# Loading self attention's first query and key tiles inside the projection stage

**Trace summary.** The page is one execution under the profiler, slowest core; times in us unless marked ns, Lnnn a source line. Parts: engine busy times, 40 slices in busy tenths (PEclk is TensorE's granted clock), DMA queues, the critical chain, the costliest instruction groups (busy, mean ns, idle before and its releaser), DMA issues. The chain is left out here.

```text
span 2833.4 us, 39987 instructions
## 1 busy us (share of the span) xinstructions
PE 2710.7 (96%) x12704; PEld 1795.0 (63%) x12704; DVE 1606.8 (57%) x3852; ACT 1237.7 (44%) x2624; POOL 408.7 (14%) x494
## 2 busy tenths in 40 slices
PE   7999969999999999999999989889989999999998
PEld 6788844444444444444444478667768888888887
DVE  5554357777778777777777388467643222122211
ACT  2322113555555555555555534388843223332232
POOL 4000012000000000000000322088547000000000
PEclk9999978999999999999999999999999999999999
DMA  7656563222222222222222388455431000000000
GB/s 220 225 182 208 179 152 84 68 68 68 68 69 69 69 69 67 57 63 61 62 61 53 103 221 252 174 172 179 142 127 42 30 30 30 22 9 30 30 16 15
DMA packets 137813, 272.39 MB, mean 96 GB/s; under 512 B 24773, under 2 KB 54725, under 8 KB 132362
## 3 DMA queue, kind: packets, MB, share of 16 engines
q1 hardware_dynamic: 132394, 254.57, 31.2%
q0 software_dynamic: 5216, 15.33, 1.9%
HBM read 175.44 MB, written 99.98 MB: 97 GB/s over the span
## 5 line engine op out<-in xcount | busy, mean ns | idle before, releaser
L1157 ACT ACTIVATE sa_pr<-sa_st 128x512 f32<-128x512 f32 (+3 forms) x1280 | 610.4, 532 | 557.6 <-DVE sa_st L1220 318.1
L1125 PE MATMUL sa_ov<-sa_pr,sa_v 128*33 128x512 f32 (+3 forms) x2560 | 533.8, 538 | 0.0
L1206 DVE TENSOR_REDUCE sa_part<-sa_mp 128x1 f32<-128x512 f32 (+3 forms) x768 | 411.0, 581 | 113.0 <-PE sa_mp L1106 113.0
L1116 PE MATMUL sa_st<-sa_q,sa_k 97*128 97x512 f32 (+3 forms) x1280 | 440.6, 413 | 16.2 <-ACT sa_pr L1157 12.8
L1116 PEld LDWEIGHTS sa_st<-sa_q,sa_k 97*128 97x128 f32 x1280 | 216.4, 189 | 316.4 <-ACT sa_pr L1157 209.7
L1106 PE MATMUL sa_mp<-sa_k,sa_q 96*128 96x512 f32 (+3 forms) x1280 | 372.7, 385 | 26.2 <-DVE sa_mp L1184 20.0
L1858 PE MATMUL ff_o<-ff_w,ca_q 128*128 128x512 f32 x1536 | 373.4, 392 | 3.8 <-DVE ca_q L1911 3.8
L1203 DVE CUSTOM_DVE_ANT_0 sa_mp<-sa_mp,sa_ub 128x512 f32<-128x512 f32 (+3 forms) x512 | 317.2, 662 | 77.5 <-PE sa_mp L1106 66.7
L147 PE MATMUL ff_f<-ff_ln_hi,ff_w 128*128 128x512 f32 x1024 | 337.2, 390 | 2.9 <-DVE ff_ln_lo L272 2.9
L1858 PEld LDWEIGHTS ff_o<-ff_w,ca_q 128*128 128x128 f32 x1536 | 285.7, 188 | 65.6 <-DVE ca_q L1911 3.7
L1911 DVE TENSOR_TENSOR ca_q<-ca_v,ca_q 128x512 fp32r<-128x512 f32 x128 | 97.7, 763 | 379.9 <-ACT ca_q L1894 379.9
(11 more groups left out here) (198 smaller groups left out, 3302.0 us busy)
## 6 DMA issues: line engine op xcount, KB each, us to landing
sa_q<-scratch_q SPq DMA_DIRECT2D x96, 256.0 KB, 7.9
sa_k<-scratch_k SPq DMA_DIRECT2D x96, 256.0 KB, 8.7
scratch_q<-qkv_qst SPq DMA_DIRECT2D x32, 512.0 KB, 7.0
scratch_k<-qkv_qst SPq DMA_DIRECT2D x32, 512.0 KB, 5.7
scratch_q<-sao_qst SPq DMA_DIRECT2D x32, 512.0 KB, 4.5
ca_q<-scratch_q SPq DMA_DIRECT2D x32, 512.0 KB, 4.3
scratch_v<-qkv_vst SPq DMA_DIRECT2D x8, 1056.0 KB, 5.2
sa_v<-scratch_v SPq DMA_DIRECT2D x16, 528.0 KB, 12.8
```

Of the source, the lines that this page charges most:

```text
L1116: pe.matmul(st[bank(u, h)][:, 0:w], ks[n.par][:, h, kb * P:(kb + 1) * P], qs[n.par][:, h, g * GW + c0:(g + 1) * GW], start=True, stop=True ...
L1125: last = pe.matmul(ov[64 * h:64 * h + VW, c0:GW], vs[n.par][:, kb, h, :], pr[:, u % 4, h, 0:GW - c0], start=(u in opens), stop=(u in ends))
L1157: act.activation(pr[:, u % 4, h, 0:w], st[bank(u, h)][:, 0:w], ACT.Exp, scale=SCALE).then_inc(s["exp"], 1)
L1206: dve.tensor_reduce(to, tile, AX_X, ALU.max).then_inc(s["red"], 1)
```

**Timings so far.**

| what | value |
|---|---|
| median of 3 runs | 2832.87 us |
| profiled execution | 2835.19 us, span 2833.4 us |
| TensorE matmul busy | 2710.7 us, 96% |
| VectorE busy | 1606.8 us, 57% |
| ScalarE busy | 1237.7 us, 44% |
| GpSimd busy | 408.7 us, 14% |
| granted TensorE clock, mean | 0.982 |
| DMA, whole span | 96 GB/s mean |
| DMA from 330 to 425 us | 158 GB/s mean |
| last output store issued | at 2827.09 us |

**Reference program.**

```python
x = src; x = x + _mha(_ln(x), _ln(x), enc..., eb)           # encoder, 77 tokens
h = _ln(x); memory = x + relu(h @ enc_ff1_w.T + b1) @ enc_ff2_w.T + b2
sb = _rel_bias(dec_rel_self, Tt, Tt) + causal[None]
yn = _ln(y, dec_n1_s, dec_n1_b)
y = y + _mha(yn, yn, dec_sa_in_w, dec_sa_in_b, dec_sa_out_w, dec_sa_out_b, sb)   # q, k, v; softmax; values; output
y = y + _mha(_ln(y), memory, dec_ca..., cb)
y = y + relu(_ln(y) @ dec_ff1_w.T + b1) @ dec_ff2_w.T + b2
```

**Patch.**

- A new class `Pair` holds the first query tile, the first key tile and the two value tiles of self attention for the length of the whole program. In `project` their memory serves as the normalised tokens of even groups (key tile), the staging ring of all groups but the last (query tile) and the values' staging of odd groups (value tiles). The last group's queries and keys are staged where the tokens `x` were.
- In the last group's first four blocks SyncE issues the 12 loads of the first pair's queries and keys.
- The stage no longer waits for the odd groups' values stores, the last group's among them; self attention waits for them on a semaphore that lives on, just before it loads the first values.
- Of the fills before self attention's first matmul, VectorE does three, the first one the only one that the matmul waits for; GpSimd does the others, the first key tile's row of ones in the last projection group. The matmuls of the first scores wait for all of them.
- Semaphores of `Pair` are cleared in a closing block of their own at the end of the program. Tiles of later stages (cross attention, output, feed-forward) move into the kept tiles; their waits stay as they are.

```diff
+FIRST_LOADS = [[(half, j, to) for half, j, to in itertools.product(range(2), range(3), range(2))][3 * m:3 * m + 3]
+               for m in range(4)]
...
-        qst = k.sb("qkv_qst", [P, 4, 2, GW], F32R)
-        vst = k.sb("qkv_vst", [P, 2, NPAIR, TT, 2, VW])
+        qst = [t.rearrange("p (n l t) -> p n l t", n=4, l=2)
+               for t in (pair.flat_q, x[:].rearrange("p s i f -> p (s i f)").bitcast(F32R))]
+        qst = [qst[g == NG - 1] for g in range(NG)]
+        vst = [k.sb("qkv_vst", [P, NPAIR, TT, 2, VW])[:],
+               pair.v[:].rearrange("p (a k h e) -> p a k h e", a=NPAIR, k=TT, h=2)]
...
-        norm = Norm(k, "ln1", lncols, ident)
+        norm = Norm(k, "ln1", lncols, ident, split=[(pair.half(0, False), pair.half(1, False))])
...
+            def load_first(m):
+                if m == 0:
+                    sp.wait_ge(norm.s["normed"], TT * NG)
+                    for n in range(4):
+                        sp.wait_ge(s[f"q{n}"], 16 * (2 * NG - 2))
+                for half, j, to in FIRST_LOADS[m]:
+                    pair.load(sp, dr, to, slice(0, 2 * HD), 0, HALVES[half], j, (pair.q, pair.k), pair.s[("in0", "rest0")[half]])
...
+                    if i == NG - 1 and m < len(FIRST_LOADS):
+                        load_first(m)
...
-            for n in range(2):
-                sp.wait_ge(s[f"v{n}"], 16 * NG // 2)
+            sp.wait_ge(s["v0"], 16 * NG // 2)
...
             split.run(pool)
+            pool.wait_ge(s["mm"], NM * (NG - 1))
+            pool.memset(raw(pair.k[3 * HD:QK]), 1.0).then_inc(pair.s["ones"], 1)
...
+class Pair:
+    def __init__(self, k):
+        self.q = k.sb("sa_q0", [P, 2, T], F32R)
+        self.k = k.sb("sa_k0", [P, 2, T], F32R)
+        self.v = k.sb("sa_v", [P, 2 * KB * 2 * VW])
+        self.s = k.sems("sa", "in0 in1 rest0 rest1 ub0 ub1 ones stored")
...
+    def load(self, sp, dr, to, pair, b, half, j, dst, sem):
+        src, parts, tile = ((dr["qk"][0], Q_PARTS, dst[0]), (dr["qk"][1], K_PARTS, dst[1]))[to]
+        tok = slice(b * T + half.start, b * T + half.stop)
+        rows = src[parts[j], pair, tok].rearrange("(h d) t -> d h t", d=HD)
+        sp.dma_start(raw(tile[j * HD:(j + 1) * HD, :, half]), rows).then_inc(sem, 16)
...
-            def load(n):
+            def load(n, ahead=False):
...
+                if not ahead:
+                    for done, half in zip((s[f"in{to}"], s[f"rest{to}"]), HALVES):
+                        for j in range(3):
+                            for of in range(2):
+                                pair.load(sp, dr, of, heads_of.cols(2 * HD), b, half, j, (qs[to], ks[to]), done)
+                else:
+                    sp.wait_ge(s["stored"], 16 * NG // 2)
...
-            load(Step(0, 0, UNROLL))
-            sp.wait_ge(s["init"], inits)
+            load(Step(0, 0, UNROLL), ahead=True)
...
-            pool.wait_ge(s["in0"], 16 * 7)
+            pool.memset(raw(ks[1][3 * HD:QK]), 1.0).then_inc(s["ones"], 1)
+            pool.wait_ge(s["ones"], 2)
+            pool.memset(ub[1][:, :, 0:2 * P], 0.0).then_inc(s["ones"], 1)
+            pool.wait_ge(s["ones"], 3)
             weights.run(pool)
...
-            pe.wait_ge(s["init"], inits)
+            pe.wait_ge(s["init"], 1)
             for a in range(OPENING_STEPS):
                 max_step(Step(0, 0, UNROLL), a)
+            pe.wait_ge(s["init"], inits)
+            pe.wait_ge(s["ones"], 3)
...
-            for t in ks:
-                dve.memset(raw(t[3 * HD:QK]), 1.0).then_inc(s["init"], 1)
+            dve.memset(mp[0][:], 0.0).then_inc(s["init"], 1)
             dve.memset(part[:], NEG).then_inc(s["init"], 1)
-            for t in ub:
-                dve.memset(t[:, :, 0:2 * P], 0.0).then_inc(s["init"], 1)
-            dve.memset(ov[:], 0.0).then_inc(s["init"], 1)
-            dve.memset(mp[0][:], 0.0).then_inc(s["init"], 1)
-            dve.wait_ge(s["init"], inits)
+            dve.memset(ub[0][:, :, 0:2 * P], 0.0).then_inc(s["init"], 1)
+            dve.wait_ge(s["init"], inits - 1)
...
                 if a == 0:
                     waits(dve, s["max"], GB * n)
+                    landed(dve, n, "ub", 1)
...
     with k:
+        k.sems_live_here()
         ident = k.sb("ident", [P, P])
+        pair = Pair(k)
```

**Forecast.** TensorE was taken to set the span nearly everywhere (96% busy), except for a 20.0 us rest at the seam. First reduction 13.3 us earlier, at most 1 from the clock, about 1.5 lost at the end: 13 less, 2820.0 us, range 2815 to 2826.

**After the run.** The edit hardly moved the run time (-0.37%).

The changed kernel takes 2823.14 us (median of 7 runs, 2820.0 to 2827.99) against 2833.63 us before (7 runs, 2831.19 to 2836.4): ratio 0.9963, 95% interval 0.9953 to 0.9973, so 10.5 us less. The profiled execution, 2827.99 us, is the slowest of the seven, with a span of 2826.2 us, 7.2 us under that of before.

What follows compares the result with a forecast made beforehand.

Steps and rivals of the forecast that it cites:

- the sum of 13 us: Whole program: 13.3 us from an earlier first reduction, at most 1 from the clock, against about 1.5 for a closing stage.
- Three things in a line: Seam of projection and self attention: values' store, stage end with first loads, and VectorE's fills hold TensorE idle 20.0 us.
- The second pair's loads: Self attention: the second pair of heads still waits for its loads, which move with the rest; no size given.
- First reduction, forecast at 392.5: Start of self attention: VectorE's first reduction at about 392.5 instead of 405.8, 13.3 us less.
- Self attention was expected to begin 4.8 us earlier: End of projection: without the wait for the store, the stage ends about 4.8 us earlier, near 388.6.
- the bias tile was to queue behind the values' store: Start of self attention: bias tile, 3.0 us on an empty queue, lands near 390.6 behind the rest of the store.
- The closing stage, forecast at 1.5 us: Program's end: one more closing stage for the tiles' own semaphores costs about 1.5 us by estimate.
- The clock, forecast at a gain of at most 1 us: Opening of self attention: a shorter rest may lift TensorE's halved clock, worth 1 us at most.
- The feared contention: Last projection group: 7 MB at 158 GB/s take 44 us, TensorE stalls, time unchanged at 2833; unlikely, 0.04 within 0.2%.

**Why the prediction was right, and which terms were off.**

The forecast was 2820.0 us with a range of 2815 to 2826; the kernel took 2823.14 us, and 2823.7 in a second set. Direction and mechanism were right; the sum of 13 us was 1 to 2.5 us too large against the 12.0 and 10.5 us measured, and some of its terms were right only together. Below, the lead is how much earlier the same instruction starts than in the trace of the kernel before.

**The main cause.** TensorE rested 19.95 us between projection and self attention, and rests 5.21 now. The first row-maximum reduction leads the kernel before by 14.8 us. Two parts make nearly all of it:

- The end of the stage no longer waits for the values' store: from the store's issue to the next stage's first load 7.48 us became 3.18, 4.3 us less. With the wait alone put back it was 7.35 again, and the kernel took 2828.9 us instead of 2823.7.
- From that first load to the first reduction 12.39 us became 2.93, 9.5 us less, and this needs the early tiles and the short fills together (short: VectorE's two longest fills are GpSimd's now, and TensorE waits for one fill only). With the tiles alone loaded late it was 12.02 us (2831.55 us in all), with the long fills alone put back 12.50 (2830.33), with both put back 12.51 (2830.04).

The rest, 1.1 us, is a projection that ended earlier already, which the forecast did not have. All traces of kernels made from the changed one show 0.9 to 1.4 us there, against a single trace of before; its cause was not tested.

**Three things in a line.** The prediction said that store, stage end and fills stand in a line, with the tiles arriving just before the last fill ends. That is what the runs show, with a sharper reading: fills and tile loads stand side by side, and taking away either alone is worth 0.5 us or less. The second pair's loads did move with the rest, from 444.05 to 431.11 us.

**The long fills.** In the kernel before, two of VectorE's seven fills write ones to one partition of 4096 elements, and from the end of the first to the end of the second it is 4.28 us. The Trainium skill, "VectorE: DVE Perf Modes", section on zero memsets issued as uint32, says that a memset takes one cycle per element; at the 0.96 GHz that the page gives, 4096 elements are 4.27 us by estimate. The trace agrees in this spacing, and for the last fill, 1024 elements, too: its end comes 1.08 us after the end of the fill before, against 1.07 us by the same estimate. The fills' own records are shorter, 3.47 and 0.91 us, with idle time shown ahead of them.

**First reduction, forecast at 392.5, measured at 390.98.** Two steps were off. Self attention was expected to begin 4.8 us earlier, at 388.6. It began at 388.05, but the store's part of that is only 4.3 us, and the projection that ended 1.1 us early made up for the difference, which is luck. And the bias tile was to queue behind the values' store, which is the step that failed: it let VectorE start 2.93 us after its issue, and 2.87 with the queue empty, so the store's remainder cost it nothing. The values themselves must wait for that store: it was issued at 384.87, landed 4.8 us later, and their load went out at 389.69. The Trainium skill, "DMA: Bandwidth & Descriptors", section on two DMAs through the same engine, says that the order an author has is the completion semaphore. No run here tried without it.

**What the sum left out.** The change put VectorE's fill of the values' bank `sa_ov` between its last row-maximum reduction ahead of the first scores and those scores, and TensorE waits 1.50 us for it; the lead drops from 14.8 to 13.2 us. With that fill moved into VectorE's wait for the bias tile the scores started at 406.15 instead of 407.72 and the lead stayed at 14.7. This term was missing. The sum of 13 nevertheless matched the lead at the first scores, since the first reduction had been forecast 1.5 us too late, which made up for it: that agreement is luck.

**The closing stage, forecast at 1.5 us.** The forecast's 1.5 us had no row behind it. The lead at the last output store's issue was 7.8 us and at the span's end 7.2, and 9.8 and 9.2 in a second trace of the same kernel: the stage costs 0.6 us.

**The clock, forecast at a gain of at most 1 us.** It gave none. The granted clock fell to 0.50 (1.2 GHz) inside the rest of 5.2 us, 2.6 us after the last projection matmul had ended, and came back to 1.00 (2.4 GHz) near 420.5 us, 31 us after the first self-attention matmul; in the kernel before it came back near 434.5, 29 us after. The Trainium skill, "TensorE: Matmul & The Clock Gate", section on what is actually happening, says that activity releases the throttle. The trace agrees in the order of events: TensorE had been busy 5.80 of 6 us, from 415 to 421, when the clock rose. It stayed at 0.50 from 393 to 405 us, where TensorE was busy 10.49 of 12 us and VectorE, with 11.37, was the busier. Later the clock took something back. The changed kernel's first trace lost 3.2 us of its lead between ScalarE's first two copies of finished values (428 to 460 us), at a clock of 0.53 where the kernel before had 1.00; a second trace of the same kernel lost 1.0 us there at 0.73, and the kernel with the fill of `sa_ov` moved lost nothing at 1.00. So this loss varies from run to run. That the clock is its cause is read from the traces; no run made or removed it.

**The feared contention.** The forecast's other way was that 3 MB of early loads and 4 MB of stores need 44 us at 158 GB/s and so hold up the staging tiles. That rate was what had flowed there, not a limit: DMA rose from 148 to 216 GB/s in the last group (345 to 385 us), and the group's matmuls took 41.7 us before and after.

The gain is thus a lead of 13.2 us at the first scores, less 0.6 at the end, less what the stages between vary by, which leaves the 10.5 and 12.0 us measured in two sets. How much of the last 1 to 2 us is chance stays open.

**What to carry to other kernels.**

At a seam between stages, list everything that the first instruction waits for, and when each ends: where two waits run side by side, removing one shows nothing, and a small experiment with each alone would wrongly call both useless. Load the next stage's first tiles into buffers that the last iteration no longer needs, wait for a store only where its data is read, and give long fills of few partitions to an idle engine. A fill moved off the first wait has to land in a gap, not ahead of the next thing that waits.

**What the runs showed of the hardware.**

- A load of 256 KB issued 3.2 us after a store of 1056 KB on the same queue, while that store was under way, let its reader start 2.93 us after issue, as on an empty queue (2.87 us).
- A fill of one partition with 4096 elements took 3.47 us on VectorE and 3.51 on GpSimd, by their records; a fill of 128 partitions with 1024 elements took 0.91 us on VectorE. From end to end of consecutive fills VectorE needed 4.28 and 1.08 us.
- A rest of 5.2 us was followed by a granted clock of 0.50 until near 420.5 us, 31 us after TensorE's next matmul; after a rest of 20 us it was 29 us. About the same work met clocks of 0.53, 0.73 and 1.00 in three traces, and the same kernel spread over 8 us (2818.43 to 2825.96, and 2820.0 to 2827.99), as much as most parts of this change are worth.
